# Each rotation's matrix exponential in its own PSUM bank, ahead of the first expert

**Trace summary.** The page is one execution under the profiler, slowest core; times in us unless marked ns, Lnnn a source line. Parts: engine busy times, 40 slices in busy tenths (PEclk is TensorE's granted clock), DMA queues, the critical chain, the costliest instruction groups (busy, mean ns, idle before and its releaser), DMA issues.

```text
span 107.5 us, 2606 instructions; the slowest of 8 cores (105.9 to 107.5 us)
## 1 busy us (share of the span) xinstructions
PE 99.8 (93%) x817; PEld 90.1 (84%) x817; DVE 75.8 (71%) x304; ACT 61.6 (57%) x165; POOL 42.2 (39%) x90
## 2 busy tenths in 40 slices
PE   6899999659989999999999999999999999999970
PEld 6898389545549997999999959999999999999950
DVE  5697999992498883796583767779739596267382
ACT  4065396858737898728348531836446654936440
POOL 8411300740940307985004844630877710540000
PEclk9999999955799999999999999999999999999998
DMA  2889999400000000000000000000000100010002
GB/s 61 213 224 239 321 302 332 188 6 3 0 0 6 0 0 0 6 0 0 3 0 6 3 0 0 0 0 6 0 3 0 54 4 0 0 49 0 6 33 65
DMA packets 2477, 5.73 MB, mean 53 GB/s; under 512 B 352, under 2 KB 1440, under 8 KB 2208
## 3 DMA queue, kind: packets, MB, share of 16 engines
q1 hardware_dynamic: 2464, 5.57, 17.3%
HBM read 5.05 MB, written 0.52 MB: 52 GB/s over the span
## 4 chain that ended last, share of the span: by engine, by line
PE 80%; DVE 10%; issue 3%; POOL 3%; ACT 1%; POOLq 0%; ACTq 0%
PE pb L1797 24%; PE pb L1781 7%; PE pb L1782 6%; PE pb L1783 6%; PE pa L1632 4%; PE pb L1621 3%; PE pa L1692 3%; PE pb L1716 2%; PE pa L1647 2%; PE pa L1758 2%; DVE xbd L1345 2%; PE pa L1706 2%; POOL hrs L457 2%; PE pa L1675 1%; PE pb L1586 1%
## 5 line engine op out<-in xcount | busy, mean ns | idle before, releaser
L746 ACT ACTIVATE hT<-pb,prm 128x256 f32<-128x256 f32 x64 | 27.6, 472 | 21.1 <-PE pb L1783 11.5
L1797 PE MATMUL pb<-w2s,hT 128*128 128x128 f32 x252 | 32.5, 275 | 0.0
L1797 PEld LDWEIGHTS pb<-w2s,hT 128*128 128x128 f32 x252 | 30.3, 191 | 0.0
L1288 DVE SCALAR_TENSOR_TENSOR acc<-pb,wr,acc 128x128 f32<-128x128 f32 x55 | 16.7, 345 | 6.5 <-PE pb L1797 6.3
L1781 PE MATMUL pb<-xnh,w1l 128*128 128x256 f32 x64 | 21.1, 330 | 0.0
L1783 PE MATMUL pb<-xnh,w1h 128*128 128x256 f32 x64 | 17.9, 280 | 0.0
L1782 PE MATMUL pb<-xnl,w1h 128*128 128x256 f32 x64 | 17.9, 280 | 0.0
L1781 PEld LDWEIGHTS pb<-xnh,w1l 128*128 128x128 f32 x64 | 12.1, 189 | 0.6 <-issue 0.2
L1782 PEld LDWEIGHTS pb<-xnl,w1h 128*128 128x128 f32 x64 | 12.2, 190 | 0.0
L1783 PEld LDWEIGHTS pb<-xnh,w1h 128*128 128x128 f32 x64 | 12.0, 188 | 0.0
L505 POOL TENSOR_TENSOR w1l<-w1f,w1h 128x256 fp32r<-128x256 f32 x8 | 6.1, 779 | 10.1 <-ACT w1h L702 10.1
(11 more groups left out here) (218 smaller groups left out, 204.6 us busy)
## 6 DMA issues: line engine op xcount, KB each, us to landing
w1f<-in_w SPq DMA_DIRECT2D x1, 1024.0 KB, 10.5
w2s<-in_w SPq DMA_DIRECT2D x1, 1024.0 KB, 14.9
vbd<-in_ctx_v SPq DMA_DIRECT2D x1, 792.0 KB, 13.9
xs<-in_x SPq DMA_DIRECT2D x1, 384.0 KB, 4.1
gmat<-in_gens SPq DMA_DIRECT2D x1, 384.0 KB, 5.6
cT<-in_ctx_t SPq DMA_DIRECT2D x1, 384.0 KB, 8.1
out<-res SPq DMA_DIRECT2D x3, 128.0 KB, 1.7
prm<-in_params SPq DMA_DIRECT2D x1, 287.0 KB, 10.6
```

The lines of the kernel that those rows point to most:

```text
L746: a.activation(hT[:, e % 2, f, :], pb[:, f, 0:T], ACT.Gelu, bias=b1[:, HF * e + f:HF * e + f + 1]).then_inc(s_h, 1)
L1288: ins = v.scalar_tensor_tensor(out=acc[:, par, c, :], in0=product, scalar=weight, in1=acc[:, par, c, :], op0=ALU.mult, op1=ALU.add)
L1797: ins = m.matmul(output_bank(t, e, c), hT[:, e % 2, f, P * c:P * c + P], w2s[:, HF * e + f, :], start=(f == 0), stop=(f == HF - 1))
```

**Starting point.**

| what | value |
|---|---|
| time, median of 3 runs | 110.02 us (109.98 to 110.94) |
| time of the profiled execution | 109.37 us |
| its span on the slowest core (core 5) | 107.5 us |
| TensorE busy in the span | 99.8 us (93%) |
| VectorE, ScalarE, GpSimd busy | 75.8, 61.6, 42.2 us |
| the chain that ended last | TensorE 80%, VectorE 10% |
| TensorE's idle time from 34 us to 100 us | under 0.5 us in all |

**Reference program.**

```python
def block(x, ctx):
    x = x + mlstm(layernorm(x), ctx, ctx)          # 4 heads, gates, causal decay matrix, head norm
    xn = layernorm(x) twice, scaled and shifted    # feed-forward part
    abel = gelu(xn @ abel_w + abel_b)
    w = softmax of the two best of 8 gate logits
    moe = sum over 8 experts of w[e] * (gelu(xn @ W1[e] + b1[e]) @ W2[e] + b2[e])
    for i in range(3):
        moe = moe @ expm(gens[i])                  # gens[i] is 128 x 128 and skew-symmetric
    g = sigmoid(concat([abel, moe]) @ gc_w + gc_b)
    return x + abel * (1 - g) + moe * g
```

**Change tried.** Each rotation r gets a bank of its own (`exp_bank`: `pb[:, 0]`, `pb[:, 1]`, `pa[:, 2]`) and semaphores of its own, and its joins, turns and squarings are separate from those of the other two; copies are 128 wide and not 384. All of rotations 0 and 1 and part of rotation 2 stand ahead of `hidden(0, 0, 0)`, whose banks are those of rotations 0 and 1. The normalised queries of tiles 1 to 3 are made on ScalarE as scale * x + shift. `norm_t` on ScalarE, which wrote both copies of the normalised tokens, is split in `norm_t` and `norm_high`. The context of tiles 1 to 3 is loaded ahead of tile 0's values. The programs of all engines are ordered anew.

```diff
         def exponent_bank(t):
             return pa[:, 2, :] if t == 0 else pb[:, 2 + (t - 1) % 2, :]
+        def exp_bank(r):
+            return (pb[:, 0, 0:P], pb[:, 1, 0:P], pa[:, 2, 0:P])[r]
...
+            load_tiles(cT, ctx_t, 1, s_c)
             load_tiles(vbd, ctx_v, 0, s_v)
-            load_tiles(cT, ctx_t, 1, s_c)
...
+            def query_norm(t):
+                act.wait_ge(s_shift, 1)
+                for c in range(C):
+                    n = C * t + c
+                    ins = a.activation(xq[:, n, :], xs[:, t, c, :], ACT.Identity, bias=shift[:, n:n + 1],
+                                       scale=rstd[:, n:n + 1])
+                ins.then_inc(s_xq[1], 1)
...
-            def square_transposed(k):
-
-                last = k == HALVINGS - 1
-                act.wait_ge(s_exp_ps, NROT * (SERIES + 2 * k + (1 if last else 2)))
-                rots = NROT - 1 if last else NROT
-                a.activation(um[:, k % 2, 0:rots, :].rearrange("p r n -> p (r n)"), pa[:, 0, 0:rots * P], ACT.Copy
-                             ).then_inc(s_exp_u, 1)
+            def series_turned(r):
+                act.wait_ge(s_product[r], JOINS + 1)
+                a.activation(um[:, 1, r, :], exp_bank(r), ACT.Copy).then_inc(s_turned[r], 1)
+            def square_turned(k, r):
+                act.wait_ge(s_product[r], JOINS + 2 * k + (2 if k == HALVINGS - 1 else 3))
+                a.activation(um[:, k % 2, r, :], exp_bank(r), ACT.Copy).then_inc(s_turned[r], 1)
...
-            def exp_square(k):
-                dve.wait_ge(s_exp_ps, NROT * (SERIES + 2 * k + 1))
-                if k < HALVINGS - 1:
-                    v.tensor_copy(tm[:, (k + 1) % 2].rearrange("p r n -> p (r n)"), pa[:, 2, 0:NROT * P]
-                                  ).then_inc(s_exp_t, 1)
-                else:
-                    v.tensor_copy(tm[:, (k + 1) % 2, NROT - 1, :], pa[:, 2, 0:P]).then_inc(s_exp_t, 1)
+            def exp_square(k, r):
+                dve.wait_ge(s_product[r], JOINS + 2 * k + 2)
+                v.tensor_copy(tm[:, (k + 1) % 2, r, :], exp_bank(r)).then_inc(s_straight[r], 1)
...
@@ TensorE, first expert of tile 0 @@
                     if e == 0:
-                        pe.wait_ge(s_power, 2)
-                        pe.wait_ge(s_exp_u, 2)
+                        pe.wait_ge(s_turned[0], HALVINGS + 1)
+                        pe.wait_ge(s_turned[1], HALVINGS + 1)
...
@@ TensorE, order of the program @@
             gates(3)
+            exp_join(0, 0)
+            exp_join(1, 1)
+            exp_join(1, 2)
+            causal(1)
             gates_t(1)
-            each(exp_powers_3)
+            exp_join(0, 1)
+            exp_join(0, 2)
+            exp_turn(1)
+            exp_turn(0)
+            exp_square(0, 1)
+            exp_square(0, 0)
+            exp_turn(2)
+            exp_square(0, 2)
+            exp_square_turn(0, 1)
+            exp_square_turn(0, 0)
             least_normalizer(1)
...
+            exp_square(3, 1)
+            exp_square(3, 0)
             values(1)
+            exp_square_turn(1, 2)
+            exp_square_turn(3, 1)
+            exp_square_turn(3, 0)
+            scores(2)
+            exp_square(4, 1)
+            exp_square(4, 0)
+            exp_square(2, 2)
+            weights_t(0)
             hidden(0, 0, 0)
             hidden(0, 0, 1)
-            each(exp_join, 0)
+            values(2)
+            exp_square_turn(2, 2)
             hidden(0, 1, 0)
             hidden(0, 1, 1)
             output(0, 0)
-            each(exp_turn)
             hidden(0, 2, 0)
             hidden(0, 2, 1)
             output(0, 1)
-            each(exp_square, 0)
...
```

More of the change, by code:

```diff
@@ L283, in build @@
         s_exp_ps = sem("s_exp_ps")
+        s_product = [sem(f"s_product{i}") for i in range(NROT)]
+        s_straight = [sem(f"s_straight{i}") for i in range(NROT)]
+        s_turned = [sem(f"s_turned{i}") for i in range(NROT)]
         s_power = sem("s_power")
-        s_exp_t = sem("s_exp_t")
         s_exp_u = sem("s_exp_u")
-        s_series_u = sem("s_series_u")
         s_poly = [sem(f"s_poly{i}") for i in range(GROUPS)]
@@ L727, in norm_t, with norm_high @@
                 act.wait_ge(s_yT_ps, u + 1)
[L728 to L731, removed]
+                a.activation(xn[:, u % 2, :], pa[:, 0, 0:T], ACT.Identity, bias=lnb[:, 0:1], scale=lng[:, 0:1]
+                             ).then_inc(s_xn, 1)
+            def norm_high(u):
+                act.wait_ge(s_params, 16)
+                act.wait_ge(s_yT_ps, u + 1)
+                after(act, s_h_ps, HF * E * (u - 1))
+                a.activation(xnh[:, u % 2, :], pa[:, 0, 0:T], ACT.Identity, bias=lnb[:, 0:1], scale=lng[:, 0:1]
+                             ).then_inc(s_xnh, 1)
             def route(u):
@@ L780, in _ @@
             softplus(0)
-            gate_rows_of(0)
+            causal_mask()
             query_log()
             query_rstd_later()
+            query_norm(1)
+            query_norm(2)
+            gate_rows_of(0)
+            exp_transposed(0)
+            exp_power(0)
             decay(0)
             least_normalizer(0)
+            query_norm(3)
             transposed(1)
+            transposed(2)
             query_heads(1, 0)
             query_heads(1, 1)
-            query_heads(1, 2)
-            exp_power(0)
-            transposed(2)
+            exp_power(1)
             transposed(3)
             head_squares(0)
+            exp_transposed(1)
+            query_heads(1, 2)
+            query_heads(1, 3)
             head_log(0)
             head_rstd(0)
-            query_heads(1, 3)
             weights_high(0)
             weights_high(1)
-            weights_high(2)
-            exp_transposed(0)
+            query_heads(2, 0)
+            query_heads(2, 1)
+            query_heads(2, 2)
+            query_heads(2, 3)
+            query_heads(3, 0)
             gate_size(1)
@@ L803, in _ @@
             softplus(1)
+            weights_high(2)
+            series_turned(1)
+            series_turned(0)
+            weights_high(3)
+            weights_high(4)
+            series_turned(2)
             norm_log(0)
             norm_rstd(0)
-            exp_power(1)
+            query_heads(3, 1)
+            square_turned(0, 1)
+            square_turned(0, 0)
+            least_normalizer(1)
             gate_rows_of(1)
-            least_normalizer(1)
+            norm_t(0)
             gate_rows_of(2)
-            norm_t(0)
-            weights_high(3)
-            weights_high(4)
+            query_heads(3, 2)
             weights_high(5)
+            weights_high(6)
+            weights_high(7)
+            square_turned(0, 2)
+            square_turned(1, 0)
+            square_turned(1, 1)
             gate_rows_of(3)
-            exp_transposed(1)
+            norm_high(0)
             decay(1)
+            square_turned(2, 0)
+            square_turned(2, 1)
             decay(2)
             decay(3)
+            route(0)
+            square_turned(3, 1)
+            square_turned(3, 0)
+            square_turned(1, 2)
+            square_turned(4, 1)
+            square_turned(4, 0)
+            weights_t(0)
+            gelu_abel(0)
+            head_squares(1)
             gelu(0, 0, 0)
             gelu(0, 0, 1)
-            gelu_abel(0)
-            head_squares(1)
+            square_turned(2, 2)
             gelu(0, 1, 0)
-            query_heads(2, 0)
             gelu(0, 1, 1)
-            route(0)
-            query_heads(2, 1)
             gelu(0, 2, 0)
             gelu(0, 2, 1)
[L830 to L833, removed]
             gelu(0, 3, 0)
@@ L866, in _ @@
             sums_t(0)
+            weights_t(1)
             gelu(1, 4, 0)
@@ L1428, in _ @@
-            largest_sums(1)
-            second_rank(0)
-            second_hot(0)
-            series_transposed()
+            largest_sums(1)
+            safe_sums(1)
+            decayed(2)
+            least_variance(1)
+            exp_square(2, 2)
+            square_sums(1)
+            head_variance(1)
             expert(0, 0)
+            head_scale(1)
+            head_sums(2)
+            centred_heads(2)
             expert(0, 1)
-            square_sums(1)
-            safe_sums(1)
@@ L1436, in _ @@
-            exp_square(0)
-            least_variance(1)
-            head_variance(1)
-            head_scale(1)
-            expert(0, 2)
-            decayed(2)
             norm_stats(1)
+            exp_square(3, 2)
+            negative_sums(2)
             norm_moments(1)
             norm_variance(1)
-            exp_square(1)
+            expert(0, 2)
+            norm_apply(1)
+            largest_sums(2)
             expert(0, 3)
-            negative_sums(2)
-            largest_sums(2)
+            expert(0, 4)
@@ L1449, in _ @@
+            exp_square(4, 2)
+            expert(0, 5)
+            square_sums(2)
             safe_sums(2)
-            norm_apply(1)
-            head_sums(2)
```

(189 more changed lines are left out.)

313 lines of the change are left out of this document (152 added, 161 removed).

**Forecast.** TensorE, without idle time from the first expert at 33.12 us on, was taken to set the time: 7.1 us leave that stretch, less 3.6 us of cost ahead of it, net 3.5 us, giving 106.5 us, between 104.0 and 109.3 us.

**Outcome.** New time over old: 1.0473, so slower.

The changed kernel takes 115.84 us (median of 4 runs, 114.66 to 117.73) where the kernel before takes 110.48 us (median of 4, 109.98 to 111.11). The ratio is 1.0473, with a 95% interval of 1.0396 to 1.055.

A forecast was written before the change was run, and what follows sets the result against it.

The forecast's parts named there:

- 3.6 us for the work: Ahead of the first expert: total cost set against the 7.1 us, from its later start plus 0.7 us for VectorE.
- What leaves the stretch behind the first expert: TensorE from the first expert on: 29 products (5.9 us), tile 2's scores (1.0) and one transpose (0.2) go, 7.1 us.
- The step that failed: TensorE ahead of the first expert, 20 to 30 us: absorbs 4 to 5 of 7.1 us free; start moves to about 36 us.
- 3.5 us shorter: Whole kernel: the forecast net gain, 7.1 us leaving behind the first expert less 3.6 us of cost ahead of it.
- one chain, eleven products with a copy behind each: Ahead of the first expert: about 0.9 us a round, 10 us from about 20 us on; fits if VectorE's queue is short.
- The allowance of 0.7 us for the series terms: VectorE ahead of the first expert: 0.7 us more for taking on series terms and joins while already busy.
- The way to the other side: Squarings' copies queue behind tile 0's norm and routing, 1.4 us a round; first expert at 41 us, kernel 111.5 us.
- 0.08: Whole kernel: the chance given to the change making it slower by over 1%.

**Why the prediction was wrong.**

The prediction was 106.5 us, faster; the kernel takes 115.84 us against 110.48 us, ratio 1.0473.

**Main cause:** the first expert of tile 0, from which on TensorE has no idle time to speak of, starts 10.6 us later (32.1 to 42.7 us, medians over the cores), and only 5.2 us less is left behind it (74.3 to 69.1 us). Of the 10.6 us, 7.2 us belong to the reordered work ahead of it and 3.4 us to two memsets; the forecast had 3.6 us for the work and nothing for the memsets.

**What leaves the stretch behind the first expert: right in kind, 7.1 us forecast, 5.2 us measured.** The prediction took 29 products at 0.20 us, tile 2's scores and a transpose. Thirteen of the 29 are turns (transposes, one record each), and in the kernel before a turn takes 0.13 us and a squaring 0.21 us; by these prices the sum is 6.2 us. So the term was priced too high. TensorE gave 1.6 us of it back in two new waits, 0.9 us for the first gelu output and 0.7 us for a later one, the first behind ScalarE's table load for the gelu. That makes 4.6 us; the other 0.6 us are not accounted for.

**The step that failed: "filled with products the stretch should take in some 4 to 5 us of the 7.1 at no cost, so the start moves from 33.1 to about 36 us".** With the memsets back in front the first expert still starts 7.2 us later than before (39.3 against 32.1 us), where 3.6 us were forecast. In sum nothing was taken in at no cost. The rows divide the delay in two.

- From the transposes of the normed tile to the first expert it is 10.8 us with the memsets back and 6.8 us before (core 0 of both). There was no room: TensorE is busy for 6.79 of these 6.80 us before, at a granted clock of 1.00. The prediction read the slowest core, whose clock was 0.69 there. What was put in cost its own time: nine squarings, eight turns, tile 2's scores and the transpose of the weights, less three joins that left, are 3.5 us by these prices, of 4.0 us measured.
- The transposes themselves start 3.5 us later (28.5 against 25.0 us). Here there was idle time and a slow clock (0.65 from 20 us to the transposes, core 0). The clock from 20 to 30 us did rise from 0.83 to 1.00 on this core (1.7 us by these rows), and the first expert was not earlier for it. TensorE waits here for products' copies (0.26 and 0.37 us), and VectorE, which has to serve the new joins too, is busy for 9.81 of the 10 us, from 7.85 us before. Between two steps of tile 0's own norm (scaling, residual) it now does the later tiles' gates and three joins, and 2.09 us pass where 0.73 us passed. That is read from the rows; no run takes it away.

The windows for the changed kernel with the memsets back and then for the kernel before, core 0 (busy TensorE, its weight loads, VectorE, ScalarE, GpSimd, granted clock, DMA):

```profile
20.00:30.00 10.00, 8.76 (x58) 6.47 (x58) 9.81 (x35) 9.11 (x32) 5.45 (x10) 1.00 0.03 11
```

```profile
20.00:30.00 10.00, 9.22 (x43) 5.86 (x43) 7.85 (x28) 7.25 (x24) 6.27 (x12) 0.83 0.02 9
```

**When tile 0 begins: never looked at, 3.4 us.** The prediction priced the exponential only. The reordered programs also moved the clearing of the query heads, 1.76 us on VectorE and 1.80 us on GpSimd, from the time in which the first input is loaded to just behind it. The kernel before with nothing but these two memsets moved (and their semaphore split) takes 114.43 us against 110.17 us: ratio 1.0376 (1.0313 to 1.044). Put back in the changed kernel they bring the median first expert from 42.7 to 39.3 us and the median span from 111.7 to 108.9 us. So they are about half of the loss of 5.4 us of span, and the largest part that one edit shows; with them back in front the changed kernel's span is still 2.5 us longer than that of the kernel before, and not 3.5 us shorter. Three things are in it, as rows show. VectorE's first two queries take 2.12 us beside GpSimd's memset and 0.60 us without it. ScalarE waits 1.48 us for VectorE's memset. And TensorE, which waits 1.68 us for these queries (core 0), then runs at about half rate for some us on seven of the eight cores, whose values of tile 0 start 0.9 to 2.6 us later than on the eighth. No run separates the three. The Trainium skill, "SBUF — State Buffer", section "Who interferes with whom", says that VectorE's `tensor_scalar` in a two-port mode and a GpSimd instruction exclude each other for a whole instruction; the 2.12 and 0.60 us agree with it.

**What holds the first expert: only half seen.** The prediction named one chain, eleven products with a copy behind each, 0.9 us a round and 10 us in all. From the first join to the first expert it is 18.1 us (core 0, memsets back), and TensorE idles for only 1.4 us of them: what stretches the rounds is TensorE's other work between them, in its fixed order. A second chain was moved ahead of the first expert as well: tile 0's routing, with a table load of 1.28 us for its tanh, five GpSimd operations and a transpose, and then a second table load of 1.28 us for the gelu. From the normed tile's transposes to the first expert it is 10.8 us with both chains, 9.5 us with four of five squarings left out (with the memsets late, where both chains also take 10.8 us), 10.8 us with the routing moved behind, and 7.4 us with both. Each hides the other. The Trainium skill, "ScalarE: Activation LUTs", section "What ACT_TABLE_LOAD costs", gives about 1283 ns for a load and about 1380 ns for a drain beside it; the rows agree with the first, and the second is not seen in them, as the tanh starts 0.01 us behind its load.

**VectorE's share.** The allowance of 0.7 us for the series terms was put in the wrong place. Six terms cut from 384 to 24 columns took 1.9 us off VectorE and moved nothing (first expert 39.15 against 39.19 us).

**The way to the other side** was named as an expert that starts at 41 us and a kernel of 111.5 us, through copies that queue behind tile 0's norm and routing, 1.4 us a round. The first expert started at 42.7 us, and the routing was in it. The rounds were longer still (18.1 us for eleven products), but through TensorE's order and not through queued copies, and the memsets were in no scenario. 0.08 was a small chance for a reorder of all five programs.

**Open:** with memsets back, routing behind and four squarings left out, the first expert still starts at 35.6 us (core 0) against 31.7 us before (core 0), and the kernel takes 110.19 us against 110.47 us (medians of all). Of the 3.9 us, 3.3 us are there already at the normed tile's transposes (28.20 against 24.90 us); what holds them has no run. Not tried alone: the queries made on ScalarE (2.52 us there for 1.80 us of VectorE), the joins on VectorE, the order of the loads, and each memset by itself. Putting tile 0's exponents and values ahead of the later tiles' queries and of the third powers did not win it: the first expert came 1.1 us later (core 0; 2.6 us by the medians).

**What to carry to other kernels.**

Price everything in a reorder that stands ahead of the first use, also the clearings and constants that do no arithmetic: here two memsets, moved out of the time in which the first load was in flight, cost 4.3 us of 110. Work that is put into a stretch where the busiest engine idles is free only if the idle time isn't waits for the engines that must also serve the new work. And a stretch of 10 us is not one thing: here the idle time and the slow clock stood in its first half, and most of the new work in the second, where on a core at full clock there was no room. Read such a stretch on more than one core. When cutting one chain in front of a milestone changes nothing, cut two together before concluding that none of them holds it.

**What the runs showed of the hardware that was not expected.**

- Two `tensor_scalar` operations on VectorE, 128x128 f32 each, took 0.60 us alone and 1.87 to 2.30 us when GpSimd cleared 128x2048 f32 beside them; the clearing itself took 1.80 us in either case.
- After the longer wait for the first queries, TensorE ran at about half rate on core 0 of the changed kernel: eight warm-up records took 1.91 us (7.80 us on), and with the memsets back 1.06 us (6.02 us on), though the granted clock of that stretch reads 1.00 in both. On core 1 the granted clock reads 0.52 and 0.50 from 9 to 13 us and the rows are as slow (2.06 us for eight). The record of the granted clock can miss such a stretch; the durations of equal rows show it.
- With more work in the slow stretch the clock there was higher (0.83 before, 1.00 with the memsets back, core 0), but the time of the milestone behind it did not follow.
- A 128x128 f32 transpose left one record and took 0.13 us to the next row (mean of fifteen), a 128x128 f32 product two records and 0.21 us. Priced alike, 24 of them came to 4.9 us; with all 24 cut out of the kernel before, the stretch behind the first expert got 3.0 us shorter and TensorE waited 1.0 us more in it.
